# A three-stage pipeline on one core: TensorE's order at the turn and in the middle of a step, with VectorE's to match

## The chip, the cores and the metric

The kernel runs on one core of a Trainium2 chip. The metric is device time in microseconds (us) of one execution, as a median over runs. A core has five engines that work through queues of their own, in order: TensorE (matmuls, into the eight banks of PSUM), VectorE (DVE), ScalarE (ACT), GpSimd (POOL) and SyncE (SP, which only starts transfers here). They wait for one another by semaphores.

## The reference

Eight batches of 128 rows by 512 columns pass through two layers, each a gated attention and a gated feed-forward part (FFN). Cut to what matters:

```python
x = x + tanh(g_xattn[0]) * autocorrelation(layernorm(x), ctx, ctx)        # stage A
x = x + tanh(g_ffn[0])   * ffn_block_max(layernorm(x), c1, c2, w1, w2t)   # stage B
x = x + tanh(g_xattn[1]) * latent_attention(layernorm(x), ctx, ...)       # stage C
x = x + tanh(g_ffn[1])   * head_ffn(layernorm(x), up, down, perm)         # stage D

# A: corr = ifft(fft(q) * conj(fft(k))).real over 128 positions; the nine largest delays of each
#    channel; softmax over them; a weighted sum of v shifted by each delay
# B: inter = x @ c1.T @ c2.T (512 -> 16 -> 1792); in each block of 32 columns the largest one is kept;
#    h = relu(x @ w1.T) at those columns only; out = h @ w2t
# C: 16 heads; queries from 64 latents, keys and values from 32 latents of the context; softmax
# D: per head gelu(x[:, perm] @ up) @ down, put back in the old order
```

## The kernel before

The Fourier transforms of stage A are matmuls with tables. Stage B works in four chunks of hidden columns (512, 512, 512, 256); its large matmuls run in three passes over numbers split in a high and a low part.

The batches run through A, B and C as a software pipeline. Step t, for t = 0 to 8, holds stage A of batch t, stage B of batch t - 1 and stage C of batch t - 2, where these exist: the flags `a`, `b` and `c` in the code. Steps 2 to 7 hold all three. Step 8 has no stage A. Stage D needs rows of all batches in the order of `perm`: the result of each batch is stored in scratch memory, and GpSimd gathers rows from there, first for batches 0 to 5 during step 8. Stage D itself and stage C of the last batch follow in `last_step`.

The order of the work on each engine is written out by hand: the `step` functions of TensorE, VectorE, ScalarE and GpSimd list calls, and each call begins with the semaphores that it waits for. A call that has to wait holds up all that stands behind it on its engine.

Lines that come up below, with the function that issues them:

- TensorE: L773 four (or two) transposes, in `ffn_T`, `attention_T`, `hidden_T`, `probs_T`, `weights_T`, `attended_T`, `result_T`, to be told apart by what they read; L795 `context_coefficients` (two context transforms, j = 0 and 1); L800 `query_coefficients`; L809 `correlations`; L831 `weight_coefficients` (two weight transforms); L836 `mixed` (four matmuls); L850 `gate_1`; L859 `gate_2` of a chunk; L869 `hidden` of a chunk (12 matmuls); L889 `ffn_out`; L905 `latents`; L915 `queries`; L949 `attended`.
- VectorE: L1173 and L1175 statistics (`first_stats` for stage A, and inside the residuals for the others); L1179 the normalisations (`first_normalise` writes `xn`, the second one FFN's input `ffn`, the third one `x2n`, `head_normalise` writes `x3n` in `probs_all`); L1241 `gate_low`; L1332 `transposed_low`; L1186 `corr_products`; L1193 to L1205 `top_nine`; L1253 to L1262 `mask` of a chunk; L1270 `masked_hidden` of a chunk; L1284 `keys_low`; L1232 `first_residual`.
- ScalarE: L583 and L585 the two copies of `ffn_T`; L590 `gate_high`, which writes `r_s`; L606 to L614 the copies of the latents (L610 writes `cq`, the input of `queries`); L579 writes `wT`, the input of the weight transforms; L649 the copy of `result`, with a store behind it.
- GpSimd: L452 and L454, one small addition and one power, for the root of each normalisation.

Three dependences matter. `hidden` of chunk 0 waits for all three of b_xT, the last of which is `transposed_low`, and that stands behind `gate_low` on VectorE. `hidden_T(q)` waits for `masked_hidden(q)`. And the correlations wait for `corr_products`, which needs the query transform:

```python
            def hidden(q, s):
                pe.wait_ge(*b_h.upto(s, q))
                pe.wait_ge(*b_xT.upto(s))
            def correlations(s):
                pe.wait_ge(*a_xc.upto(s))
                pe.wait_ge(*a_kf.upto(s, 2))
```

## Time and profile before

| what | value |
|---|---|
| median of 3 runs | 418.97 us (418.71 to 419.32) |
| the profiled execution, its own time | 418.94 us |
| its span, from the first instruction to the last | 417.1 us |
| busy in the span: TensorE, VectorE, ScalarE, GpSimd | 91%, 78%, 51%, 19% |
| mean granted TensorE clock | 0.992 |

The profile is of one execution. All times in its rows are us from the start of the span. A busy share counts an engine's instructions alone, and a busy TensorE is not TensorE at its peak: matmuls overlap, and the ends of their rows are modelled. The next row's start is therefore a better measure of how long a group holds TensorE than the row's own length.

### The profile page before, as it was taken

To read this page: it belongs to the slowest core of one execution; us is meant where nothing else is said; L and a number is where in the kernel's file an instruction comes from. 1 tells how busy PE (TensorE), PEld (TensorE's weight loads), DVE (VectorE), ACT (ScalarE), POOL (GpSimd) and SP (SyncE) were. 2 spreads that over 40 slices of the span, in tenths; PEclk is the share of its full clock that TensorE was granted. 3 is DMA by queue.
4 is the path that set the end of the run, shared out by engine and by line. 5 is a ranking of instruction groups with operands and counts; after the bars stand their busy time and mean duration, and the time that the engine had idled before them with its cause. 6 is when DMAs were issued, how large, how long until landed. Compare 5 with 4: busy or idle time off the path is not lost.

```text
span 417.1 us, 7441 instructions
## 1 busy us (share of the span) xinstructions
PE 381.6 (91%) x2684; PEld 276.5 (66%) x2690; DVE 325.0 (78%) x733; ACT 211.3 (51%) x593; POOL 79.4 (19%) x104
## 2 busy tenths in 40 slices
PE   6897889999999999999999999999999899998961
PEld 3335665787768777886688678867787578764540
DVE  3857895899689987998799879996999687546631
ACT  5646521646174716481556246642755244469551
POOL 1286644100110011000200020003000140022153
PEclk9999999999999999999999999999999999999996
DMA  8865300020012001010102010201010373022132
GB/s 290 307 202 196 127 2 25 1 78 2 10 41 74 4 0 52 25 53 2 51 2 75 2 50 3 77 0 50 2 27 2 131 259 115 2 64 77 64 124 80
DMA packets 19172, 28.67 MB, mean 69 GB/s; under 512 B 1728, under 2 KB 10944, under 8 KB 19136
## 3 DMA queue, kind: packets, MB, share of 16 engines
q1 hardware_dynamic: 9552, 17.50, 12.5%
q0 software_dynamic: 1616, 6.42, 4.3%
q10 hardware_dynamic: 7968, 4.26, 3.2%
q8 instruction: 22, 0.36, 0.4%
q14 instruction: 14, 0.11, 0.1%
HBM read 22.02 MB, written 6.29 MB: 68 GB/s over the span
## 4 chain that ended last, share of the span: by engine, by line
PE 43%; DVE 34%; ACT 11%; issue 8%; POOL 1%; DMA 1%; ACTq 0%; DVEq 0%; SPq 0%; POOLq 0%
PE bank L889 9%; PE bank L773 7%; PE bank L836 6%; PE bank L869 5%; DVE ffn L1270 3%; PE bank L831 3%; ACT probs_all L633 3%; PE bank L972 3%; DVE eq L1255 3%; DVE kmax L1260 3%; DVE eq L1262 2%; DVE work L1186 2%; DVE bmax L1253 2%; PE bank L795 2%; DVE work L1198 2%
## 5 line engine op out<-in xcount | busy, mean ns | idle before, releaser
L452 POOL TENSOR_TENSOR vare<-mv,eps 128x1 f32<-128x1 f32 x32 | 7.3, 229 | 285.3 <-DVE mv L1175 285.3
L633 ACT ACTIVATE probs_all<-bank,nsmax 128x128 f32<-128x128 f32 x128 | 45.2, 389 | 24.0 <-DVE nsmax L1291 24.0
L596 ACT ACTIVATE hT_hi<-bank 128x512 fp32r<-128x512 f32 (+1 forms) x32 | 17.4, 545 | 75.6 <-PE bank L773 75.6
L889 PE MATMUL bank<-w_hi,hT_hi 128*128 128x512 f32 x112 | 35.4, 432 | 0.8 <-ACT hT_hi L596 0.6
L869 PE MATMUL bank<-w_hi,x1T_hi 128*128 128x512 f32 (+1 forms) x128 | 34.5, 392 | 0.3 <-DVE x1T_lo L1332 0.3
L869 PE MATMUL bank<-w_lo,x1T_hi 128*128 128x512 f32 (+1 forms) x128 | 31.4, 367 | 0.0
L889 PE MATMUL bank<-w_lo,hT_hi 128*128 128x512 f32 x112 | 31.4, 396 | 0.0
L889 PE MATMUL bank<-w_hi,hT_lo 128*128 128x512 f32 x112 | 31.3, 395 | 0.0
L869 PE MATMUL bank<-w_hi,x1T_lo 128*128 128x512 f32 (+1 forms) x128 | 31.2, 366 | 0.0
L836 PE MATMUL bank<-work,inv 128*128 128x512 f32 x64 | 28.9, 594 | 0.5 <-DVE work L1224 0.5
L633 ACT ACTIVATION_READ_ACCUMULATOR probs_all<-bank,nsmax 128x1 f32 x128 | 29.4, 229 | 0.0
L773 PE MATMUL bank<-ident,ffn 128*128 128x128 f32 x144 | 22.8, 276 | 6.5 <-DVE ffn L1270 6.3
L773 PE MATMUL bank<-ident,probs_all 128*128 128x128 f32 x192 | 26.9, 275 | 0.9 <-ACT probs_all L633 0.8
L1339 DVE TENSOR_TENSOR hT_lo<-bank,hT_hi 128x512 fp32r<-128x512 f32 (+1 forms) x32 | 19.9, 622 | 8.1 <-ACT hT_hi L596 8.0
L889 PEld LDWEIGHTS bank<-w_hi,hT_hi 128*128 128x128 f32 x112 | 19.9, 189 | 8.6 <-issue 4.1
L773 PEld LDWEIGHTS bank<-ident,probs_all 128*128 128x128 f32 x192 | 22.1, 140 | 5.3 <-ACT probs_all L633 2.1
L869 PEld LDWEIGHTS bank<-w_lo,x1T_hi 128*128 128x128 f32 x128 | 22.5, 189 | 4.3
L773 PEld LDWEIGHTS bank<-ident,ffn 128*128 128x128 f32 x144 | 17.1, 140 | 12.2 <-DVE ffn L1270 8.9
L869 PEld LDWEIGHTS bank<-w_hi,x1T_lo 128*128 128x128 f32 x128 | 22.4, 188 | 4.2
L869 PEld LDWEIGHTS bank<-w_hi,x1T_hi 128*128 128x128 f32 x128 | 20.6, 189 | 5.9 <-issue 3.6
L889 PEld LDWEIGHTS bank<-w_hi,hT_lo 128*128 128x128 f32 x112 | 21.0, 188 | 5.3 <-DVE hT_lo L1339 0.4
L889 PEld LDWEIGHTS bank<-w_lo,hT_hi 128*128 128x128 f32 x112 | 21.1, 188 | 5.0
(174 smaller groups left out, 862.3 us busy)
## 6 DMA issues: line engine op xcount, KB each, us to landing
probs_all<-in_w SPq DMA_DIRECT2D x8, 512.0 KB, 3.9
scratch<-probs_all ACTq DMA_DIRECT2D x14, 256.0 KB, 2.3
ctx_in<-in_ctx SPq DMA_DIRECT2D x8, 256.0 KB, 3.4
x_and_x<-in_x SPq DMA_DIRECT2D x8, 256.0 KB, 3.6
q_and_va<-in_ctx_t SPq DMA_DIRECT2D x8, 256.0 KB, 2.6
x_and_x2n<-in_w SPq DMA_DIRECT2D x3, 512.0 KB, 5.6
q_and_va<-in_w SPq DMA_DIRECT2D x3, 512.0 KB, 4.4
probs_all<-in_c2r SPq DMA_DIRECT2D x2, 448.0 KB, 6.9
```

The source lines that it names most:

```text
L596: act.activation(hT_hi[:, 0:n], bank[4][:, 0:n], ACT.Copy).then_inc(b_hT.sem, 1)
L633: e = act.activation(pr[:, k % 2, r, :], bank[k][:, r * P:(r + 1) * P], ACT.Exp, bias=nsmax[:, r, k:k + 1], accum_out=sums[:, r, k:k + 1])
L773: m = pe.transpose(dst[:, k * P:(k + 1) * P], src[:, k * P:(k + 1) * P], ident[:])
L831: pe.matmul(bank[1 - j][:], fwd[:, 2 + j, :], wT, start=True, stop=True).then_inc(a_wf.sem, 1)
L836: m = pe.matmul(bank[1][:], inv[:, 2 + j, :], xo[:, j, :], start=j == 0, stop=j == 3)
L869: m = pe.matmul(bank[6][:, 0:n], x[:, k, :], w[:, k, k0:k0 + n], start=j == 0, stop=j == len(passes) - 1)
L889: m = pe.matmul(bank[7][:], x[:, k * P:(k + 1) * P], w[:, k0 // P + k, :], start=q == 0 and j == 0, stop=q == nq - 1 and j == len(passes) - 1)
L972: m = pe.matmul(up_bank(r)[:, cols], up[g][rows, r, :], rhs[rows, :], start=True, stop=True)
L1255: dve.tensor_tensor(blocks(eq[:, 0:n]), blocks(bank[5][:, 0:n]), wide(bmax), ALU.is_equal)\
L1260: dve.tensor_reduce(kmax[:, 0:nb], blocks(key[:, 0:n]), AX, ALU.max).then_inc(b_kmax.sem, 1)
L1270: dve.scalar_tensor_tensor(out=h[:, 0:n], in0=bank[6][:, 0:n], scalar=0.0, in1=eq[:, 0:n], op0=ALU.max, op1=ALU.mult).then_inc(b_h.sem, 1)
L1339: dve.tensor_tensor(hT_lo[:, 0:n], bank[4][:, 0:n], hT_hi[:, 0:n].bitcast(F32), ALU.subtract)\
```

## The change

No instruction is added to the computation and none is taken out. Calls are put in another order on all four engines.

- **The turn, TensorE.** `ffn_T` comes ahead of the second result transposes: `result_T(1)` of batch t - 3 is moved from the end of step t - 1 to behind `ffn_T` in step t. `gate_1` stands between the two context transforms. `hidden(0)` goes directly behind `gate_2(0)`, and the latents behind it.
- **The middle, TensorE.** `hidden_T(2)` goes behind `weight_coefficients` and `attended`.
- **VectorE.** `first_stats` of the next batch goes ahead of the second normalisation, `first_normalise` of the next batch from the next step to just ahead of the third normalisation. `masked_hidden(0)` goes ahead of `keys_low`. In step 1, `top_nine` is cut in two, and `masked_hidden(1)` stands between the parts.
- **ScalarE** makes the result's second copy and store behind FFN's copies of the next step. **GpSimd** computes the first root behind the second one.

```diff
@@ GpSimd, step @@
                 elif a:
-                    if t > 1:
-                        inverse_root(0, a_ln, a_rstd, t)
-                    else:
+                    if t == 1:
...
                 if 0 < t < NB:
                     inverse_root(1, b_ln, b_rstd, t)
+                if 0 < t < NB - 1:
+                    inverse_root(0, a_ln, a_rstd, t + 1)
                 if b:
                     inverse_root(2, c_ln, c_rstd, t - 1)
@@ ScalarE, step @@
                 if b:
                     ffn_T(sb_)
+                if t >= 3:
+                    result(1, t - 3, False)
                 if b:
                     gate_high(sb_)
...
-                if c:
-                    result(1, sc, not a)
                 if not a:
+                    result(1, sc, True)
                     gelu(0, 2, 4)
@@ TensorE, step @@
                 if b:
                     ffn_T(sb_)
+                if t >= 3:
+                    result_T(1, t - 3)
                 if a and t != 1:
-                    context_coefficients(sa)
+                    context_coefficients(sa, (0,) if c else (0, 1))
                 if b:
                     gate_1(sb_)
                 if t == 1:
                     query_coefficients(sa)
+                if a and c:
+                    context_coefficients(sa, (1,))
                 if c:
                     attention_T(sc)
                 if b:
                     gate_2(0, sb_)
+                    hidden(0, sb_)
                 if c:
                     latents(sc)
                 if b:
-                    hidden(0, sb_)
                     gate_2(1, sb_)
...
-                if b:
-                    hidden_T(2, sb_)
                 if a:
                     weight_coefficients(sa)
                 if c:
                     attended(sc)
                 if b:
+                    hidden_T(2, sb_)
                     hidden(3, sb_)
...
                     head_up(0)
-                if c:
                     result_T(1, sc)
@@ VectorE @@
             def first_normalise(s, par):
+                dve.wait_ge(*a_q.upto(s - 1))
                 normalise(0, xn[:], x_in[par], a_rstd, a_xn, s)
...
-                if a and t != 1:
-                    first_normalise(sa, par)
+                if t == 0:
+                    first_normalise(0, 0)
                 if b:
                     mask(0, sb_)
+                if b:
+                    masked_hidden(0, sb_)
                 if c:
                     keys_low(sc)
-                if b:
-                    masked_hidden(0, sb_)
...
                 if a and t != 1:
+                    top_eight(sa)
                     top_nine(sa)
                 if b:
                     hidden_low(0, sb_)
                 if t == 1:
+                    top_eight(sa)
+                if b:
+                    masked_hidden(1, sb_)
+                if t == 1:
                     top_nine(sa)
-                if b:
-                    masked_hidden(1, sb_)
...
                 if c:
                     head_normalise(sc)
+                if 0 < t < NB - 1:
+                    first_stats(t + 1, 1 - par)
                 if a:
                     second_normalise(sa, par)
...
                 if 0 < t < NB - 1:
-                    first_stats(t + 1, 1 - par)
+                    first_normalise(t + 1, 1 - par)
                 if b:
                     third_normalise(sb_)
```

Three places as the engines' queues hold them. First TensorE at the turn into a step t = 3 to 7, before: `probs_all` is the result that is transposed, `ffn` FFN's normalised input, `x_and_x2n` the third one, `c_s` the gating weights.

```order
L773 MATMUL bank<-ident,probs_all 128x128 x4
L773 MATMUL bank<-ident,ffn 128x128 x4
L795 MATMUL bank<-ctx_in,fwd 128x512 x2
L850 MATMUL bank<-ffn,c 128x128 x4
L773 MATMUL bank<-ident,x_and_x2n 128x128 x4
L859 MATMUL bank<-c_s,r_s 128x512
L905 MATMUL bank<-x_and_x2n,wq 32x128 x2
L905 MATMUL bank<-q_and_va,wkv 32x128
...
L869 MATMUL bank<-w_hi,x1T_hi 128x512 x4
```

The same place now (lines are one higher in this file):

```order
L774 MATMUL bank<-ident,ffn 128x128 x4
L774 MATMUL bank<-ident,probs_all 128x128 x4
L796 MATMUL bank<-ctx_in,fwd 128x512
L851 MATMUL bank<-ffn,c 128x128 x4
...
L774 MATMUL bank<-ident,x_and_x2n 128x128 x4
L860 MATMUL bank<-c_s,r_s 128x512
L870 MATMUL bank<-w_hi,x1T_hi 128x512 x4
...
L906 MATMUL bank<-x_and_x2n,wq 32x128 x2
```

FFN's transposes changed places with the result's, `gate_1` (L851) parts the two context transforms, of which the second is among the rows left out, and the first FFN chunk (L870) stands ahead of the latents (L906).

Second, TensorE in the middle, before: `work` holds stage A's tables and weights, `ffn` the masked hidden values of chunk 2.

```order
L773 MATMUL bank<-ident,work 128x128 x4
L773 MATMUL bank<-ident,probs_all 128x128 x8
L773 MATMUL bank<-ident,ffn 128x128 x4
L831 MATMUL bank<-work,fwd 128x512 x2
L949 MATMUL bank<-probs_all,q_and_va 32x128 x16
L869 MATMUL bank<-w_hi,x1T_hi 128x256 x4
```

And now:

```order
L774 MATMUL bank<-ident,work 128x128 x4
L774 MATMUL bank<-ident,probs_all 128x128 x8
L832 MATMUL bank<-work,fwd 128x512 x2
L950 MATMUL bank<-probs_all,q_and_va 32x128 x16
L774 MATMUL bank<-ident,ffn 128x128 x4
L870 MATMUL bank<-w_hi,x1T_hi 128x256 x4
```

The four transposes of `ffn` moved behind the weight transforms and `attended`.

Third, VectorE from the end of one step to the mask of the next, before: `bn` and `mv` are statistics, `r_s` the split output of `gate_1`.

```order
L1276 SCALAR_TENSOR_TENSOR x_and_x2n<-bank,tgate,x_and_x 128x512
L1173 BN_STATS bn<-x_and_x2n 128x6
L1175 BN_AGGR mv<-bn 128x2
L1173 BN_STATS bn<-x_and_x 128x6
...
L1179 TENSOR_SCALAR x_and_x2n<-x_and_x2n,mv,rstd 128x512
L1241 TENSOR_TENSOR r_s<-bank,r_s 32x128 x2
L1332 TENSOR_TENSOR x1T_lo<-bank,x1T_hi 128x512
L1179 TENSOR_SCALAR xn<-x_and_x,mv,rstd 128x512
L1253 TENSOR_REDUCE bmax<-bank 128x16
```

And now:

```order
L1282 SCALAR_TENSOR_TENSOR x_and_x2n<-bank,tgate,x_and_x 128x512
L1176 BN_STATS bn<-x_and_x2n 128x6
L1178 BN_AGGR mv<-bn 128x2
L1182 TENSOR_SCALAR xn<-x_and_x,mv,rstd 128x512
L1182 TENSOR_SCALAR x_and_x2n<-x_and_x2n,mv,rstd 128x512
L1247 TENSOR_TENSOR r_s<-bank,r_s 32x128 x2
L1338 TENSOR_TENSOR x1T_lo<-bank,x1T_hi 128x512
L1259 TENSOR_REDUCE bmax<-bank 128x16
```

The normalisation that writes `xn` now stands ahead of the third one, and the statistics for it are gone from here to an earlier place.

## Rows read from the trace of the kernel before

**Rows 1.** The page's first part: busy us, share of the span, instructions.

```profile
PE 381.6 (91%) x2684; PEld 276.5 (66%) x2690; DVE 325.0 (78%) x733; ACT 211.3 (51%) x593; POOL 79.4 (19%) x104
```

**Rows 2.** Busy us by engine in six stretches, steps 2 to 7: sum, then means.

```profile
sum 260.03, PE 254.22 PEld 192.60 DVE 228.31 ACT 131.95 POOL 20.44; mean PE 42.37 PEld 32.10 DVE 38.05 ACT 21.99 POOL 3.41
```

**Rows 3.** Timeline of TensorE, the turn into step 6: start, us, what, idle before.

```profile
245.38 1.88 PE L795 MATMUL bank<-ctx_in,fwd 128*128 128x512 f32 x4
247.10 1.05 PE L850 MATMUL bank<-ffn,c 128*128 128x128 f32 x8
...
249.14 0.50 PE L859 MATMUL bank<-c_s,r_s 128*128 128x512 f32 x1 [0.48 <-DVE r_s L1241]
249.57 0.30 PE L905 MATMUL bank<-x_and_x2n,wq 128*32 128x128 f32 x2
...
250.57 1.20 PE L869 MATMUL bank<-w_hi,x1T_hi 128*128 128x512 f32 x4
...
253.47 0.41 PE L859 MATMUL bank<-c_s,r_s 128*128 128x512 f32 x1
```

**Rows 4.** Timeline of VectorE and ScalarE, the same turn.

```profile
247.41 0.55 DVE L1179 TENSOR_SCALAR x_and_x2n<-x_and_x2n,mv,rstd 128x512 f32<-128x512 f32 x1 [0.21 <-POOL rstd L454]
...
248.50 0.59 DVE L1241 TENSOR_TENSOR r_s<-bank,r_s 32x128 fp32r<-32x128 f32 x2 [0.55 <-ACT r_s L590]
...
249.12 0.69 DVE L1332 TENSOR_TENSOR x1T_lo<-bank,x1T_hi 128x512 fp32r<-128x512 f32 x1
...
252.85 0.27 ACT L606 ACTIVATE ckv<-bank 32x128 f32<-32x128 f32 x1
...
253.59 0.58 DVE L1284 TENSOR_TENSOR kv_s<-ckv,kv_s 32x128 fp32r<-32x128 f32 x2
...
254.81 1.28 DVE L1186 TENSOR_TENSOR work<-bank,work 128x512 f32<-128x512 f32 x2
```

**Rows 5.** Timeline of TensorE, ScalarE and VectorE, the middle of step 6.

```profile
272.78 0.60 ACT L579 ACTIVATE work<-bank 128x512 f32<-128x512 f32 x1
...
274.04 0.66 PE L773 MATMUL bank<-ident,ffn 128*128 128x128 f32 x4 [0.42 <-DVE ffn L1270]
...
274.53 1.88 PE L831 MATMUL bank<-work,fwd 128*128 128x512 f32 x4
...
278.88 0.60 PE L773 MATMUL bank<-ident,x_and_x2n 128*128 128x128 f32 x4
...
279.31 3.60 PE L836 MATMUL bank<-work,inv 128*128 128x512 f32 x8
...
282.95 0.75 DVE L1232 SCALAR_TENSOR_TENSOR x_and_x<-bank,tgate,x_and_x 128x512 f32<-128x512 f32 x1 [0.70 <-PE bank L836]
```

**Rows 6.** Timeline of VectorE and GpSimd around the roots, end of step 5.

```profile
241.17 0.51 DVE L1179 TENSOR_SCALAR probs_all<-probs_all,mv,rstd 128x512 f32<-128x512 f32 x1
...
241.33 0.40 POOL L452 TENSOR_TENSOR vare<-mv,eps 128x1 f32<-128x1 f32 x1 [1.59 <-DVE mv L1175]
...
242.46 0.55 DVE L1179 TENSOR_SCALAR ffn<-x_and_x,mv,rstd 128x512 f32<-128x512 f32 x1 [0.78 <-POOL rstd L454]
...
246.48 0.19 POOL L452 TENSOR_TENSOR vare<-mv,eps 128x1 f32<-128x1 f32 x1 [4.13 <-DVE mv L1175]
```

**Rows 7.** Timeline of TensorE and VectorE in step 1, around chunk 1's transposes.

```profile
49.40 0.66 PE L773 MATMUL bank<-ident,ffn 128*128 128x128 f32 x4 [1.46 <-DVE ffn L1270]
...
50.72 0.69 DVE L1339 TENSOR_TENSOR hT_lo<-bank,hT_hi 128x512 fp32r<-128x512 f32 x1 [1.38 <-ACT hT_hi L596]
```

**Rows 8.** Timeline of TensorE and ScalarE in step 8, turn and middle.

```profile
337.24 1.19 PE L869 MATMUL bank<-w_hi,x1T_hi 128*128 128x512 f32 x4
...
338.10 0.27 ACT L610 ACTIVATE cq<-bank 64x128 f32<-64x128 f32 x1
...
357.31 0.60 PE L773 MATMUL bank<-ident,ffn 128*128 128x128 f32 x4
...
358.17 1.08 PE L949 MATMUL bank<-probs_all,q_and_va 128*32 128x128 f32 x32 [0.25 <-ACT probs_all L640]
```

More of the change, by code:

```diff
@@ L784, in keep_up, with context_coefficients @@
                     pe.matmul(bank[3][:, 0:src.shape[1]], src[:, 0:P], src[:], start=True, stop=True)
-            def context_coefficients(s):
+            def context_coefficients(s, js=(0, 1)):
                 if first(s):
@@ L789, in context_coefficients @@
                 pe.wait_ge(*s_c.upto(s))
-                for j in range(2):
+                for j in js:
                     if j == 0:
@@ L1187, in corr_products, with top_eight @@
                 m.then_inc(a_xc.sem, 1)
-            def top_nine(s):
+            def top_eight(s):
                 dve.wait_ge(*a_corr.upto(s))
@@ L1196, in top_nine @@
                 dve.tensor_scalar(nmx[:], mx[:, :, 0], -1.0, None, ALU.mult).then_inc(a_nmx.sem, 1)
+            def top_nine(s):
                 for n in range(CT):
@@ L1399, in step @@
                 if t == 1:
-                    top_nine(sa)
+                    top_eight(sa)
                 if b:
                     masked_hidden(1, sb_)
+                if t == 1:
+                    top_nine(sa)
                 if c:
```

## The prediction

> **What bounds the kernel now.** I read the busy table first: TensorE is busy 91% of the span and VectorE 78% [rows 1]. That does not say which of them ends last, so I then cut the span at the starts of the context transforms. Steps 2 to 7 are alike: six stretches of 43.34 us each on average (260.03 over 6), holding 42.37 of TensorE and 38.05 of VectorE [rows 2]. TensorE is nearly full, but it is also an in-order queue in which each short wait is lost. So I followed one step (t = 6, from 245.38) in the timeline, looking for TensorE's gaps and what ends them. There are two places.
>
> The first is the turn from one step to the next. `gate_2(0)` waits for VectorE's `gate_low` and starts at 249.14; the latents start at 249.57, the first FFN chunk only at 250.57 [rows 3]. The turn ends with VectorE's `corr_products` at 254.81, which releases the correlations [rows 4]. From there to the middle both engines run almost without a gap, so a tenth won or lost at `corr_products` is a tenth of the step.
>
> The second is the middle. TensorE waits until 274.04 for the masked hidden values of chunk 2 before it turns them, and only behind that come the weight transforms (L831, 274.53). Their input, the copy `wT`, has been ready since 273.38 (272.78 + 0.60) [rows 5]. At the end of the middle VectorE waits 0.70 us for the mixing matmuls before the first residual at 282.95 [rows 5]: there TensorE ends last.
>
> **The middle, new order.** Per step t = 2 to 7: the weight transforms no longer stand behind the hidden transposes and can start at 273.4 instead of 274.53, 1.1 us earlier. `attended` follows directly. The four transposes come back behind it and cost 0.43 (the four of `attended_T` at 278.88 to the next start at 279.31 [rows 5]), without a wait, since their input is then 2 us old. Net 0.65. Does VectorE let it through? It waits 0.70 at the residual, so 0.65 fits, just. What is late next is VectorE itself: another gain here would stop at about 0.1 more. **+0.65 a step**; bounds 0.3 (should `attended` have to wait for its own copies) and 0.75.
>
> **The turn.** Three moves act on it together, so I follow the new order from the same point.
> - FFN's transposes go ahead of the result transposes, the copy on ScalarE likewise, and `gate_1` stands between the two context transforms. The two take 1.72 together (245.38 to 247.10 [rows 3]), so `gate_1` and the copy `r_s` come at least 0.86 earlier. `gate_low` waited only 0.55 for `r_s` [rows 4]. So `r_s` stops being the last input, and `gate_low` now waits for VectorE itself, which first does the third normalisation.
> - `first_normalise` of the next batch is moved from behind `transposed_low` to just ahead of the third normalisation. Its 0.55 lies in the time in which POOL computes the root for that normalisation. But the trace shows what a normalisation does to POOL: with `head_normalise` on VectorE (241.17, 0.51 us) POOL's addition takes 0.40; behind a statistics instruction, as now at 246.48, it takes 0.19 [rows 6]. I take that 0.21: the third normalisation moves from 247.41 to 247.62.
> - Then, by the spacings of today: `gate_low` at 248.15 (0.53 behind), `transposed_low` 0.62 later, 0.69 long, done at 249.46 [rows 4]. The first chunk waits for it and starts at 249.5, 1.07 us earlier than today, since the latents no longer stand ahead of it. It takes 2.90 (250.57 to 253.47 [rows 3]), plus 0.1 for weights that were loaded ahead before; the latents behind it take 1.0 (249.57 to 250.57) and end at 253.5. ScalarE's copies of them can begin at 253.6; today they begin at 252.85 [rows 4]. `keys_low` follows 0.74 after their start (252.85 to 253.59), at 254.35, and `corr_products` another 0.61 later (half of 253.59 to 254.81, in which two such operations lie), at 254.95.
>
> Today that is 254.81. So TensorE's wait at `gate_2(0)` goes, the chunk and its masked values come over a microsecond earlier, and the turn still ends **0.1 later**, because the latents feed the keys, the keys stand in VectorE's queue ahead of `corr_products`, and the queries behind them on TensorE need the same copies. Bounds: 0.25 better (POOL not held, 0.21), 0.35 worse (copies or first weights later by a quarter).
>
> A page bears on the 0.21. The Trainium skill (SBUF — State Buffer, section Who interferes with whom) says that a two-port VectorE operation, which a scalar-operand one can be, holds the port pair that it shares with GpSimd for the whole instruction, and that the other engine blocks completely. The trace agrees that POOL is held up. By the rule POOL's 0.19 would start only behind `head_normalise` (241.68), ending at 241.87; the row ends at 241.73. By the rule's 0.14 more, six turns would cost 0.8 us more and the time would be 416.2; I keep the row.
>
> **Costless moves.** `first_stats` goes ahead of the second normalisation, where VectorE waits 0.78 for POOL's root [rows 6]; the two instructions take about that. Uncovered they would cost as much, some 0.8 a step. The result's second copy and store leave about 1 us later, behind FFN's two copies; the store is needed by POOL's gathers in step 8, whose data is first read at that step's end. `gate_high` now stands behind that store on ScalarE; its result is 0.3 us too early to matter, as above. The new wait of `first_normalise` is for a matmul of the step before, long done.
>
> **Step 1.** Masked hidden values of chunk 1 go ahead of 2.9 us of top-nine work. TensorE's wait of 1.46 for them at 49.40 goes, and most of VectorE's 1.38 for the copy behind it [rows 7]; ScalarE's split copies there keep a part. The weight transforms also go ahead of the transposes. Between 0.9 (VectorE alone) and 1.9; I take **+1.4**.
>
> **Step 8.** It has no batch in its first stage, so nothing covers the latents. Today they end on TensorE at 337.24 and the copied queries' input is ready at 338.37 (338.10 + 0.27), under the FFN chunk [rows 8]. Behind the chunk that 1.13 stands open but for one gating matmul of 0.2: 0.9 lost on TensorE, which bounds this step. And the transposes of chunk 2 at 357.31 lie today in the time before `attended` at 358.17, which waits for its own copies anyway [rows 8]; behind it they cost up to 0.43, I take 0.3. Sum **-1.2**, bounds 0.6 and 1.6.
>
> **Sum.** 6 x (0.65 - 0.1) = 3.3, plus 1.4, minus 1.2: 3.5 us. The profiled execution took 418.94 (a span of 417.1 and 1.84 around it, unchanged), 0.03 from the median of 418.97. Forecast: **415.4 us**. About 0.2%, 0.84 us, is what a measurement of this kernel can tell from no change.
>
> **The rivals.**
> - *The turn pays too.* If POOL is not held by `first_normalise`, each turn gains 0.1 instead of losing 0.1: 6 x 0.75 + 0.2 = 4.7, 414.2; with the upper bounds (0.25, and 1.9 in step 1) 413. For it: today's wait of `gate_low` is real. Against: rows 6, and that the chunk's early end frees nobody, as `corr_products` waits for the keys.
> - *VectorE takes it back.* If what TensorE wins in the middle finds VectorE late at the residual, or the turn loses its full 0.35 and the middle only wins 0.35, the six steps give 0 and only steps 1 and 8 count: +0.2, 418.7. For it: VectorE runs from `corr_products` to the middle without a gap. Against: the 0.70 wait.
> - *The latents end every turn as they end step 8 (slower).* There TensorE loses 0.9 because the queries wait for copies of latents that come behind the chunk. In the other steps one query transform (0.86) stands between, and it would have to be no cover, because the copies come that much later still. At 0.9 a turn: 6 x (0.65 - 0.9) + 0.2 = -1.3, 420.2. It decides from 0.82 a turn on (0.65 + (0.2 + 0.84) / 6). For it: my sum has the queries' input ready within 0.1 us of TensorE asking for it, so any delay passes in full. Against: 0.7 more than I count is needed, and no single row in the turn is that long on this path but the chunk itself.
>
> **How the numbers follow.** The forecast case 0.55, the turn pays 0.20, VectorE takes it back 0.14 (half of it within 0.2%), slower by the latents 0.08, others 0.03. That makes faster 0.81, the same 0.11, slower 0.08. The range of 413.0 to 418.0 reaches from the upper bounds of the turn and step 1 to six steps that give little; below it, the latents' case and about half of the third are left out, 0.2 in all with the tail of the second.
>
> **What would show it.** In the profile after: steps 2 to 7 about 42.8 us apart; the weight transforms right behind the copy `wT`, and no wait of TensorE for the masked values of chunk 2; VectorE's wait before the first residual nearly gone; POOL's addition for the third root at 0.40; a new wait of `keys_low` for ScalarE's latents copies of nearly 1 us, with `corr_products` no earlier against the turn's start; a new wait before the queries of about 0.9 in step 8. I am wrong if `corr_products` moves by more than 0.3 either way, or if the middle's 0.65 is met by a new wait on VectorE.

## The result, and the profile after

The changed kernel takes 418.2 us (median of 20 runs, 417.61 to 420.50), beside 419.48 for the kernel before (20 runs, 418.71 to 420.62). The ratio is 0.9976, with a 95% interval of 0.9967 to 0.9986: it is faster by 1.0 us (0.6 to 1.4), where I had forecast 3.5. The sign is right, the size is not, and 418.2 lies just above the range that ended at 418.0. The kernel before itself took 0.5 more in these runs than the 418.97 that the forecast stood on, so what has to be explained is the gain, not the whole distance from 415.4.

I compare the two traces at one mark, the start of the mixing matmuls (L836 before, L837 after). The stretch from one mark to the next is a step.

| from mark to mark, us | before | after | gain | forecast |
|---|---|---|---|---|
| step 1 (first mark to second) | 38.85 | 37.76 | 1.09 | 1.4 |
| steps 2 to 7, six in all | 260.55 | 258.76 | 1.79 | 3.3 |
| last mark to the end of the span | 94.35 | 95.85 | -1.50 | -1.2 |
| sum | | | 1.38 | 3.5 |

All three terms came out lower than forecast, but most is missing in the middle row: 0.30 a step instead of 0.55. The first mark itself comes 1.48 later in this one execution, at a lower clock of TensorE; that is told at the end, and it is no part of the change. The profiled execution took 419.11.

The page of the changed kernel, its first part (answers to [rows 1]) and its chain of work that ended last, by engine:

```profile
PE 385.4 (92%) x2690; PEld 275.6 (66%) x2690; DVE 325.6 (78%) x733; ACT 211.2 (51%) x593; POOL 81.0 (19%) x104
...
PE 73%; DVE 13%; issue 5%; ACT 4%; POOL 3%; DMA 1%; ACTq 0%; SPq 0%; DVEq 0%; POOLq 0%
```

The same chain in the page of the kernel before:

```profile
PE 43%; DVE 34%; ACT 11%; issue 8%; POOL 1%; DMA 1%; ACTq 0%; DVEq 0%; SPq 0%; POOLq 0%
```

The waits for VectorE and ScalarE went out of the chain, and TensorE's own work came in. That looks like a success, and in the middle it is one. The six stretches of the changed kernel, cut at the marks above (before: [rows 2], other marks of the same period), the first two and the sum:

```profile
62.59:105.83 43.24, 41.93 (x279) 31.02 (x280) 36.65 (x83) 21.04 (x66) 7.58 (x9) 1.00 0.07 25
105.83:148.95 43.12, 42.69 (x289) 31.88 (x288) 38.10 (x87) 22.13 (x68) 3.68 (x8) 1.00 0.10 32
...
sum 258.76, PE 255.31 PEld 190.40 DVE 227.06 ACT 131.70 POOL 25.95; mean PE 42.55 PEld 31.73 DVE 37.84 ACT 21.95 POOL 4.33
```

Columns: stretch, length, then the busy time of TensorE, its weight loads, VectorE, ScalarE and GpSimd, the granted clock, and the busy share and GB/s of the DMA engines. The middle of step 6 in the timeline of the changed kernel (answers to [rows 5]):

```profile
272.30 0.60 ACT L579 ACTIVATE work<-bank 128x512 f32<-128x512 f32 x1
...
272.98 1.96 PE L832 MATMUL bank<-work,fwd 128*128 128x512 f32 x4
...
274.87 1.08 PE L950 MATMUL bank<-probs_all,q_and_va 128*32 128x128 f32 x32
...
275.88 0.66 PE L774 MATMUL bank<-ident,ffn 128*128 128x128 f32 x4
...
278.24 3.60 PE L837 MATMUL bank<-work,inv 128*128 128x512 f32 x8
...
281.87 0.75 DVE L1238 SCALAR_TENSOR_TENSOR x_and_x<-bank,tgate,x_and_x 128x512 f32<-128x512 f32 x1 [0.40 <-PE bank L837]
```

The weight transforms start at 272.98, right behind the copy `wT` (272.30 + 0.60), and TensorE waits nowhere up to the mixing. From the start of the correlations to the mark it is 22.55 us, before 23.17: the middle gains 0.62. VectorE's wait for the mixing fell from 0.70 to 0.40.

The mark of the step before and the end of the turn on TensorE, in the timeline of the kernel before:

```profile
235.91 3.60 PE L836 MATMUL bank<-work,inv 128*128 128x512 f32 x8
...
256.14 2.05 PE L809 MATMUL bank<-inv,work 128*128 128x128 f32 x16
```

The turn into step 6 on TensorE, in the timeline of the changed kernel (answers to [rows 3]):

```profile
235.15 3.60 PE L837 MATMUL bank<-work,inv 128*128 128x512 f32 x8
...
244.60 1.02 PE L796 MATMUL bank<-ctx_in,fwd 128*128 128x512 f32 x2
245.46 1.05 PE L851 MATMUL bank<-ffn,c 128*128 128x128 f32 x8
246.35 1.02 PE L796 MATMUL bank<-ctx_in,fwd 128*128 128x512 f32 x2
...
248.08 0.50 PE L860 MATMUL bank<-c_s,r_s 128*128 128x512 f32 x1
248.89 1.16 PE L870 MATMUL bank<-w_hi,x1T_hi 128*128 128x512 f32 x4 [0.31 <-DVE x1T_lo L1338]
...
251.84 0.30 PE L906 MATMUL bank<-x_and_x2n,wq 128*32 128x128 f32 x2
...
255.26 0.60 PE L774 MATMUL bank<-ident,ffn 128*128 128x128 f32 x4
255.69 1.58 PE L810 MATMUL bank<-inv,work 128*128 128x128 f32 x12
```

And GpSimd, VectorE and ScalarE in the same turn (answers to [rows 4, 6]):

```profile
245.54 0.53 DVE L1182 TENSOR_SCALAR xn<-x_and_x,mv,rstd 128x512 f32<-128x512 f32 x1
245.70 0.41 POOL L452 TENSOR_TENSOR vare<-mv,eps 128x1 f32<-128x1 f32 x1 [2.79 <-DVE mv L1178]
...
246.85 0.55 DVE L1182 TENSOR_SCALAR x_and_x2n<-x_and_x2n,mv,rstd 128x512 f32<-128x512 f32 x1 [0.78 <-POOL rstd L454]
247.43 0.59 DVE L1247 TENSOR_TENSOR r_s<-bank,r_s 32x128 fp32r<-32x128 f32 x2
248.06 0.69 DVE L1338 TENSOR_TENSOR x1T_lo<-bank,x1T_hi 128x512 fp32r<-128x512 f32 x1
...
252.97 0.27 ACT L606 ACTIVATE ckv<-bank 32x128 f32<-32x128 f32 x1 [0.70 <-PE bank L906]
...
253.71 0.58 DVE L1290 TENSOR_TENSOR kv_s<-ckv,kv_s 32x128 fp32r<-32x128 f32 x2 [0.66 <-ACT kv_s L608]
...
254.32 1.29 DVE L1189 TENSOR_TENSOR work<-bank,work 128x512 f32<-128x512 f32 x2
```

Read it from the mark of the step before (235.91 before, 235.15 after). `gate_low` no longer waits and comes 0.31 earlier (12.28 behind the mark, before 12.59), the first chunk 0.92 earlier (13.74 against 14.66). But the third normalisation is 0.20 later (11.70 against 11.50), `keys_low` 0.88 later, `corr_products` 0.27 later (19.17 against 18.90) and the correlations 0.31 later (20.54 against 20.23). Each step gains 0.62 in the middle and pays 0.31 at the turn.

Which engine ends the turn has changed as well. Before, the correlations start 0.05 behind the end of `corr_products` (254.81 + 1.28 = 256.09), and no trace here shows a shorter distance: VectorE comes last, though TensorE is ready only about 0.02 earlier. In the changed kernel `corr_products` ends at 255.61, and TensorE, which has not waited since the first chunk, reaches the correlations 0.08 later, 0.43 behind the start of the transposes ahead of them (255.26). Now its own queue comes last.

Step 8 of the changed kernel on TensorE and ScalarE (answers to [rows 8]):

```profile
338.83 0.50 PE L860 MATMUL bank<-c_s,r_s 128*128 128x512 f32 x1
...
338.96 0.27 ACT L606 ACTIVATE ckv<-bank 32x128 f32<-32x128 f32 x1 [4.23 <-PE bank L906]
...
340.02 1.16 PE L916 MATMUL bank<-cq,wqk 128*128 128x128 f32 x8 [0.69 <-ACT cq L610]
...
357.91 1.08 PE L950 MATMUL bank<-probs_all,q_and_va 128*32 128x128 f32 x32 [0.69 <-ACT probs_all L640]
358.92 0.65 PE L774 MATMUL bank<-ident,ffn 128*128 128x128 f32 x4
```

The queries wait 0.69 for the copies of the latents. `attended` waits 0.69 for its own copies, and the transposes of chunk 2, which lay in that time before, now come behind it.

In step 1 the waits of [rows 7] are gone or small: TensorE turns chunk 1 without a wait, and VectorE waits 0.20 instead of 1.38 for the copy behind it. Timeline of the changed kernel:

```profile
49.32 0.60 PE L774 MATMUL bank<-ident,ffn 128*128 128x128 f32 x4
...
51.09 0.69 DVE L1345 TENSOR_TENSOR hT_lo<-bank,hT_hi 128x512 fp32r<-128x512 f32 x1 [0.20 <-ACT hT_hi L596]
```

### The profile page after: what moved, and what is told of

The parts are those of the page before. It is cut to its first block, busy times and chain, and to the rows that moved or that the text cites. A ratio compares the mean times of both kernels' runs of the same rounds, so it can differ in the third digit from the quotient of the medians.

```text
span 417.2 us, 7461 instructions
## 1 busy us (share of the span) xinstructions
PE 385.4 (92%) x2690; PEld 275.6 (66%) x2690; DVE 325.6 (78%) x733; ACT 211.2 (51%) x593; POOL 81.0 (19%) x104
## 4 chain that ended last, share of the span: by engine, by line
PE 73%; DVE 13%; issue 5%; ACT 4%; POOL 3%; DMA 1%; ACTq 0%; SPq 0%; DVEq 0%; POOLq 0%
PE bank L890 17%; PE bank L870 17%; PE bank L774 9%; PE bank L837 6%; PE bank L810 4%; PE bank L832 3%; PE bank L973 3%; PE bank L936 2%; PE bank L950 2%; PE bank L916 2%; PE bank L906 2%; PE bank L860 2%; DVE bn L1176 2%; PE bank L801 2%; DVE x1T_lo L1338 1%
## 5 line engine op out<-in xcount | busy, mean ns | idle before, releaser
L452 POOL TENSOR_TENSOR vare<-mv,eps 128x1 f32<-128x1 f32 x32 | 10.1, 316 | 281.9 <-DVE mv L1178 281.9
L870 PE MATMUL bank<-w_hi,x1T_hi 128*128 128x512 f32 (+1 forms) x128 | 33.9, 387 | 2.5 <-DVE x1T_lo L1338 2.5
L870 PE MATMUL bank<-w_lo,x1T_hi 128*128 128x512 f32 (+1 forms) x128 | 31.3, 367 | 0.0
L870 PE MATMUL bank<-w_hi,x1T_lo 128*128 128x512 f32 (+1 forms) x128 | 31.2, 366 | 0.0
L837 PE MATMUL bank<-work,inv 128*128 128x512 f32 x64 | 29.0, 596 | 0.9 <-DVE work L1230 0.9
L870 PEld LDWEIGHTS bank<-w_lo,x1T_hi 128*128 128x128 f32 x128 | 22.5, 189 | 4.3
L870 PEld LDWEIGHTS bank<-w_hi,x1T_lo 128*128 128x128 f32 x128 | 22.4, 188 | 4.2
L870 PEld LDWEIGHTS bank<-w_hi,x1T_hi 128*128 128x128 f32 x128 | 20.6, 189 | 6.9 <-issue 4.8
```

The source lines that it names most:

```text
L452: pool.tensor_tensor(vare[:, n, :], mv[:, n, 1:2], eps[:], ALU.add).then_inc(done.sem, 1)
L837: m = pe.matmul(bank[1][:], inv[:, 2 + j, :], xo[:, j, :], start=j == 0, stop=j == 3)
L870: m = pe.matmul(bank[6][:, 0:n], x[:, k, :], w[:, k, k0:k0 + n], start=j == 0, stop=j == len(passes) - 1)
```

## The experiments

My theory after the traces: the middle is worth what I thought; two of the turn's moves cost time each (`first_normalise` ahead of the third normalisation, and the latents behind the first chunk); and the third move, FFN's transposes first with `gate_1` between the context transforms, gives nothing in steps 2 to 7, as something else ends the turn. The rivals were that one move alone has the whole cost, or that step 8 or the middle holds the missing time. Times are medians; each ratio is to runs of the kernel before on the same chip at the same time, whose median stood at 419.5 for the first four, 419.7 for the next three, 419.1 for the last two. Step 1 and steps 3 to 7 (their mean) are read from mark to mark:

| kernel | us | ratio, 95% interval | step 1 | a step, 3 to 7 |
|---|---|---|---|---|
| before | | | 38.85 | 43.42 |
| changed | 418.20 | 0.9976, 0.9967 to 0.9986 | 37.76 | 43.10 |
| e1, latents first | 416.27 | 0.9929, 0.9912 to 0.9946 | 37.75 | 43.03 |
| e2, `first_normalise` back | 416.73 | 0.9932, 0.9918 to 0.9946 | 37.75 | 42.92 |
| e3, both back | 415.05 | 0.9894, 0.9877 to 0.9911 | 37.78 | 42.80 |
| e4, middle alone | 415.32 | 0.9900, 0.9884 to 0.9917 | 38.36 | 42.80 |
| e5, step 8 as before | 416.73 | 0.9929, 0.9916 to 0.9943 | 37.75 | 43.14 |
| e6, copies split | 413.33 | 0.9850, 0.9835 to 0.9866 | 37.73 | 42.54 |
| e7, queries first too | 412.71 | 0.9833, 0.9820 to 0.9847 | 37.72 | 42.45 |
| e8, turn alone | 421.67 | 1.0065, 1.0046 to 1.0085 | 38.25 | 43.73 |
| e9, split in the old turn | 414.88 | 0.9888, 0.9873 to 0.9904 | 38.36 | 42.73 |

### e1: the latents ahead of the first chunk again

The edit to the changed kernel (TensorE, then VectorE):

```diff
                 if b:
                     gate_2(0, sb_)
-                    hidden(0, sb_)
                 if c:
                     latents(sc)
                 if b:
+                    hidden(0, sb_)
                     gate_2(1, sb_)
...
-                if b:
-                    masked_hidden(0, sb_)
                 if c:
                     keys_low(sc)
+                if b:
+                    masked_hidden(0, sb_)
```

> The changed kernel with one move undone: the latents stand ahead of the first FFN chunk again, and keys_low ahead of masked_hidden(0). Theory: the turn's loss of 0.33 us a step has two parts, 0.2 from first_normalise holding POOL ahead of the third normalisation and about 0.1 from the latents behind the chunk. Then corr_products comes only 0.1 a step earlier than in the changed kernel, since the chain third normalisation, its transposes, six context copies, latents copies, keys still starts 0.2 late; step 8 gets back 1.1. Sum: 1.7 faster than the changed kernel, 3.0 faster than before. Rival: the latents are the one cause of the turn's loss. Then the whole 0.3 a step comes back, 2.9 with step 8, 4.2 faster than before.

Measured: 3.0 faster than before (2.3 to 3.7), as the theory had it, not the rival's 4.2. A step gains only 0.07 on the changed kernel; the rest is step 8, where the span's end comes 94.7 behind the last mark instead of 95.85. So the latents behind the chunk cost 0.07 a step while `first_normalise` stands early, and 1.1 once.

### e2: first_normalise behind transposed_low again

```diff
-                if t == 0:
-                    first_normalise(0, 0)
+                if a and t != 1:
+                    first_normalise(sa, par)
...
-                if 0 < t < NB - 1:
-                    first_normalise(t + 1, 1 - par)
```

> The changed kernel with one move undone: first_normalise stands behind transposed_low again (its statistics stay early). Theory: POOL's addition for the third root takes 0.19 again instead of 0.41, all of the turn comes 0.2 earlier, 1.2 in six steps: 2.5 faster than before. Rival (the latents are the one cause): the 0.2 is lost in the wait for the latents' copies, the time is that of the changed kernel, 1.3 faster than before.

Measured: 2.85 faster (2.3 to 3.4); the theory's 2.5 lies inside, the rival's 1.3 outside. GpSimd and VectorE in the turn into step 5, timeline of this kernel:

```profile
200.99 0.19 POOL L452 TENSOR_TENSOR vare<-mv,eps 128x1 f32<-128x1 f32 x1 [2.79 <-DVE mv L1178]
...
201.92 0.55 DVE L1182 TENSOR_SCALAR x_and_x2n<-x_and_x2n,mv,rstd 128x512 f32<-128x512 f32 x1 [1.00 <-POOL rstd L454]
```

GpSimd's addition is 0.19 long again instead of 0.41, and the third normalisation comes 11.48 behind the mark, not 11.70. VectorE now stands idle for 1.00 there, and the step is still 0.18 shorter: time that VectorE had saved was paid back by the normalisation that waits for GpSimd.

### e3: both back

The edits of e1 and e2 together.

> Both of these moves undone at once. Theory: the turn is as long as in the kernel before (corr_products 10.3 us behind the end of the last ffn_out), the middle still gives 0.62 a step, step 1 about 1.1, and step 8 loses only the 0.4 of its transposes: 4.4 faster than before. Rival (the latents are the one cause): the same time as with the latents alone moved back.

Measured: 4.45 faster (3.7 to 5.2). Together the two moves cost 0.30 a step; undone one at a time they gave back 0.07 and 0.18. VectorE, ScalarE and TensorE in the turn into step 5, timeline of this kernel:

```profile
202.04 0.59 DVE L1247 TENSOR_TENSOR r_s<-bank,r_s 32x128 fp32r<-32x128 f32 x2
...
206.91 0.27 ACT L606 ACTIVATE ckv<-bank 32x128 f32<-32x128 f32 x1
...
207.65 0.58 DVE L1290 TENSOR_TENSOR kv_s<-ckv,kv_s 32x128 fp32r<-32x128 f32 x2 [0.61 <-ACT kv_s L608]
...
208.87 1.28 DVE L1189 TENSOR_TENSOR work<-bank,work 128x512 f32<-128x512 f32 x2
...
209.52 0.60 PE L774 MATMUL bank<-ident,ffn 128*128 128x128 f32 x4
210.21 2.05 PE L810 MATMUL bank<-inv,work 128*128 128x128 f32 x16
```

Here is the other half of the puzzle. `gate_low` does not wait any more, but `corr_products` comes 18.89 behind the mark, where it was in the kernel before (18.90). The 0.55 that VectorE won at `gate_low` [rows 4] is lost again at `keys_low`, 0.61, for ScalarE's copies of the latents. They start without a wait of their own behind six context copies. Here VectorE ends the turn: the correlations start 0.69 behind the transposes ahead of them, which hold TensorE for 0.43 in the changed kernel, and 0.06 behind the end of `corr_products`.

### e4: the middle alone

The edit to the kernel before; in step 8 the old order stays:

```diff
-                if b:
+                if b and not a:
                     hidden_T(2, sb_)
                 if a:
                     weight_coefficients(sa)
                 if c:
                     attended(sc)
+                if b and a:
+                    hidden_T(2, sb_)
                 if b:
                     hidden(3, sb_)
```

> The kernel before with one move alone: the transposes of chunk 2 behind the weight transforms and attended, in steps 1 to 7 (step 8 keeps its order). Theory: 0.62 a step in six steps, 3.7, and up to 0.4 in step 1: 3.9 faster than before. Rival (VectorE takes it back): what TensorE wins comes back as a wait on VectorE, under 1 us.

Measured: 4.2 faster (3.5 to 4.9), with steps of 42.80, the same as e3. So one moved call gives all that the new order wins in steps 2 to 7, and more than three times the whole change's gain; with the two costly moves undone, the rest of the turn's new order gives nothing. In step 1 it gives 0.49 (38.36); the rest of the change gives the other 0.60 (e8, 38.25). That this is the cut of the top nine is argued from the wait that went (1.38 to 0.20 on VectorE), as no run makes the cut alone.

### e5: step 8 alone as before

```diff
                 if b:
                     gate_2(0, sb_)
+                if c and not a:
+                    latents(sc)
+                if b:
                     hidden(0, sb_)
-                if c:
+                if c and a:
                     latents(sc)
...
+                if b and not a:
+                    hidden_T(2, sb_)
                 if a:
                     weight_coefficients(sa)
```

`keys_low` is moved alike on VectorE.

> The changed kernel, with step 8 alone in the order of before: its latents and keys_low ahead of the first FFN chunk's work, and its hidden_T(2) ahead of attended; steps 0 to 7 as changed. My theory: step 8 loses 1.5 us by the change, 1.1 before the queries (the latents stand open behind the chunk) and 0.4 before the end (the four transposes come behind attended), so this kernel is about 2.7 us faster than the kernel before, 1.5 more than the changed kernel; the stretch from the last mixing to the end of the span comes back from 95.85 to about 94.35. Rival: the loss seen in step 8 is hidden by the tail behind it, where other work sets the end; then the time is that of the changed kernel, about 1.2 faster than before.

Measured: 3.0 faster (2.4 to 3.5); the theory had 2.7, the rival 1.2. From the last mark to the end of the span it is 94.4 again. The loss of step 8 is real, and nothing behind it hides it.

### e8: the turn alone

```diff
+                if b:
+                    hidden_T(2, sb_)
                 if a:
                     weight_coefficients(sa)
                 if c:
                     attended(sc)
                 if b:
-                    hidden_T(2, sb_)
                     hidden(3, sb_)
```

> The changed kernel with the middle alone in the order of before (hidden_T(2) ahead of the weight transforms and of attended in every step); the turn, the latents behind the first chunk and step 1's split of the top nine as changed. My theory: middle and turn add up, so what is left is the turn's 0.31 later in each of steps 2 to 7 (1.9), step 8's latents behind the chunk (1.1) and step 1's split (0.6 earlier): 2.4 slower than the kernel before, about 421.9 against 419.5, steps 2 to 7 at 43.7. Rival: the turn costs the 0.1 a step of my forecast, and the rest of the missing time is the middle's: then 0.6 + 1.1 - 0.6, 1.1 slower, steps at 43.5.

Measured: 2.7 slower (1.9 to 3.6), steps of 43.73, as the theory said; the rival's 1.1 is outside. Its six stretches, the sum:

```profile
sum 262.44, PE 256.36 PEld 190.30 DVE 227.57 ACT 131.31 POOL 25.47; mean PE 42.73 PEld 31.72 DVE 37.93 ACT 21.88 POOL 4.25
```

262.44 against 260.55 before: the turn by itself costs 1.9 in six steps, and the middle (43.73 to 43.10) gives the same 0.62 beside either turn. The two halves of the change add up.

### e6 and e7: ScalarE's context copies split, then the queries first

If ScalarE's six context copies hold up the latents, three of them can go behind. e6 starts from e3 with step 8's `hidden_T(2)` in its old place:

```diff
                 if a:
-                    context_copies(sa, (1,) if t == 1 else (0, 1))
+                    context_copies(sa, (1,) if t == 1 else (0,) if c else (0, 1))
...
                 if c:
                     latents(sc)
+                if a and c:
+                    context_copies(sa, (1,))
                 if b:
                     hidden_T(0, sb_)
```

> The changed kernel with both turn moves undone (latents and keys_low ahead of the first chunk, first_normalise behind transposed_low), step 8's hidden_T(2) ahead of attended, and, new, ScalarE's latents copies between the two halves of the six context copies in steps 2 to 7 instead of behind all six. My theory: in steps 2 to 7 the turn is bound by ScalarE's six context copies, behind which the latents copies, the keys and corr_products wait; with three of them moved behind the latents copies the keys are ready 1.8 us earlier, and corr_products is then bound by the query transform, 0.25 a step earlier: 1.5 us, and 0.4 for step 8, beyond the 4.45 of the kernel with both moves undone, so about 6.3 faster than before. Rival: ScalarE's copies do not set the end of the turn (VectorE's or TensorE's own queue does); then only step 8's 0.4 comes, about 4.9 faster.

Measured: 6.3 faster (5.6 to 6.9), the theory's number. Timeline of e6, VectorE and ScalarE, the turn into step 5:

```profile
204.52 0.27 ACT L606 ACTIVATE ckv<-bank 32x128 f32<-32x128 f32 x1
...
206.51 0.58 DVE L1295 TENSOR_TENSOR kv_s<-ckv,kv_s 32x128 fp32r<-32x128 f32 x2
...
208.04 1.29 DVE L1194 TENSOR_TENSOR work<-bank,work 128x512 f32<-128x512 f32 x2 [0.22 <-PE bank L803]
```

The copies of the latents come 15.11 behind the mark instead of 16.93, `keys_low` has no wait, and `corr_products` waits for the query transform (L803). e7 puts that transform ahead of the gating of chunk 1:

```diff
                 if b:
                     hidden(0, sb_)
-                    gate_2(1, sb_)
                 if a and t != 1:
                     query_coefficients(sa)
+                if b:
+                    gate_2(1, sb_)
```

> As the kernel with the split context copies, and in addition the query transform stands ahead of gate_2(1) on TensorE, so that VectorE's corr_products can start earlier. My theory: corr_products comes about 0.2 earlier, but TensorE's own queue up to the correlations holds the same work, so a step gains 0.1 at most: 0 to 0.6 us more than the kernel with the split copies, 6.3 to 6.9 faster than before. Rival: VectorE's chain from corr_products on still sets the step's pace; then each step gains the whole 0.2, 1.4 us more, about 7.7 faster than before.

Measured: 7.0 faster (6.4 to 7.6); 0.6 more than e6 beside it (the medians), the upper end of the theory and less than half of the rival's 1.4. Timeline of e7, VectorE and TensorE:

```profile
207.66 1.29 DVE L1195 TENSOR_TENSOR work<-bank,work 128x512 f32<-128x512 f32 x2
...
209.25 1.95 PE L812 MATMUL bank<-inv,work 128*128 128x128 f32 x16
```

`corr_products` is 0.24 earlier than in e6 (18.39 behind the mark against 18.63), the correlations not at all (19.98 against 19.99): TensorE comes to them from its own queue. The 0.09 that a step gains on e6 lies behind their start, where the 16 correlations hold TensorE for 1.70 (209.25 to 210.95) instead of 1.79 (209.40 to 211.19). In the stretches of e7 a step of 42.45 holds 42.19 of TensorE. At 412.7 us this is the fastest kernel of the study, 1.7% ahead of the kernel before.

### e9: the same split in the turn of before

The kernel e4 with the edits of e6 and e7, so that FFN's transposes, `gate_1`, the normalisation and the statistics stay in the old order.

> The kernel before with the new middle (steps 1 to 7), and in the turn only ScalarE's context copies split around the latents copies and the query transform ahead of gate_2(1); FFN's transposes, gate_1 and the statistics stay as before. My theory: in the turn of before VectorE has no wait behind gate_low, so earlier keys free nothing: its 0.54 wait for the ScalarE copy r_s sets corr_products, and the kernel is as fast as the one with the middle alone, 4.2 faster than before, steps 2 to 7 at 42.8. By this the changed turn is worth 0.35 a step, but only once the copies behind it are split. Rival: the split and the early query do it by themselves, whatever the order ahead of them: steps at 42.45, about 6.3 faster.

Measured: 4.7 faster (4.0 to 5.3), steps of 42.73; the theory had 42.80 and 4.2, the rival 42.45 and 6.3. Timeline of e9, VectorE, the turn into step 5:

```profile
204.20 0.59 DVE L1246 TENSOR_TENSOR r_s<-bank,r_s 32x128 fp32r<-32x128 f32 x2 [0.54 <-ACT r_s L590]
...
209.24 0.58 DVE L1289 TENSOR_TENSOR kv_s<-ckv,kv_s 32x128 fp32r<-32x128 f32 x2
...
210.45 1.28 DVE L1191 TENSOR_TENSOR work<-bank,work 128x512 f32<-128x512 f32 x2
```

In the old turn the keys are never waited for, so early copies free nothing; `gate_low`'s wait of 0.54 stands. TensorE waits 0.48 for `gate_low` behind it (204.85) and then not at all up to the correlations (211.82), so earlier keys could not bring these forward either. Split copies and an early query transform give 0.07 a step in the old turn (42.80 to 42.73) and 0.35 in the new one (42.80 to 42.45). The new order ahead of them (FFN's transposes, `gate_1` and the statistics early) is worth 0.28 a step (42.73 to 42.45), but only with the copies split. That is where the gain of that order had gone in e3: from the wait for `r_s` to the wait for the keys.

## Why the prediction was wrong

**The step that failed** is the turn's term, 0.1 later a turn: it measured 0.31. `corr_products` came 0.27 later behind the mark, not 0.14 (which I rounded to 0.1), and the correlations came 0.31 later. My own sign of being wrong, 0.3 at `corr_products`, was too wide to catch it. One piece of it was right: GpSimd's addition took 0.41 (forecast 0.40) and the third normalisation came 0.20 later (forecast 0.21); undoing that move gives 0.18 to 0.23 a step (e2 and e1 to e3). What was mis-sized is the sum of spacings behind it, taken from the old order: from the normalisation to `corr_products` I had 7.33 (247.62 to 254.95), measured 7.47. The largest piece is the start of the first chunk, 0.14 behind `transposed_low` (248.06 + 0.69 to 248.89) where I had 0.04.

The path was wrong at its end, too. I followed VectorE to `corr_products` and did not add up TensorE's own queue, which now comes last in all six turns (0.43 from the transposes to the correlations in each). The first chunk starts 13.74 behind the mark, where the latents started 13.66 behind it before (249.57 [rows 3]), and from there to the correlations the same calls take 6.80 instead of 6.57, without a wait. The gating matmul of chunk 1, now behind the latents, holds TensorE for 0.34 (252.84 to 253.18; before 253.47 to 253.71, 0.24), the queries for 0.91 (254.03 to 254.94; before 254.57 to 255.38, 0.81), and the first chunk for 2.95 instead of 2.90, where I had added 0.1 for its first weights. Why the first two take longer no run shows. The 0.08 and the 0.23 are the whole 0.31.

Six turns at 0.31 instead of 0.1 are 1.3 us of the 2.1 that the traces' sum of 1.38 lies below my 3.5. I had named 0.35 as the worse bound of the turn, for copies or first weights that come later, and that is nearly what it was; I took the value in the middle.

**The middle**: 0.62 forecast as 0.65; here the reasoning holds, and e4 and e8 show it with and without the rest. Behind the start of the correlations the weight transforms come 1.10 earlier (17.29 for 18.39), and the four transposes hold TensorE for 0.41 (275.88 to 276.29). That VectorE lets it through holds as well, but my margin for it was wrong: its wait at the residual should nearly have gone, and 0.40 is left, as VectorE's own way there from the start of `corr_products` got shorter too (27.15, before 27.44). VectorE is not the next to be late: in e7, whose step is 0.65 shorter still, it waits there for 0.52.

**The costless moves** were free, taken together: VectorE's wait of 0.78 for the second root is filled by the early statistics, and e3, which keeps them early, has the same step as e4, which does not.

**Step 1** gave 1.09 for 1.4. The bounds of 0.9 and 1.9 hold it; by e4 the transposes give 0.49 of it, and the rest of the change, most likely the cut of the top nine, the other 0.60.

**Step 8** cost 1.50 for 1.2, inside the bounds: 1.1 by the latents (I had 0.9) and 0.4 by the transposes (0.3; the full 0.43 was in my text as the upper bound). Against e5 the first chunk starts 0.91 earlier behind the mark (13.53 and 14.44) and the queries 1.11 later (18.67 and 17.56): between them lie the latents' 1.0, the new wait of 0.69 (I had written about 0.9) and 0.33 in the chunk and around the gating matmul of chunk 1, which I had not counted. TensorE in step 8 of e5, whose mark is at 320.44:

```profile
334.88 1.19 PE L870 MATMUL bank<-w_hi,x1T_hi 128*128 128x512 f32 x4
...
338.00 1.05 PE L916 MATMUL bank<-cq,wqk 128*128 128x128 f32 x8
```

**The rivals.** The one nearest in time, "VectorE takes it back" at 418.7, had the turn's loss almost right (0.35) but a middle of 0.35, which is refuted by e4. "The turn pays too" fell with the 0.41 on GpSimd. The slower one needed 0.82 a turn, more than twice what was measured.

**The rule on GpSimd.** VectorE's `xn` runs from 245.54 to 246.07, and GpSimd's addition beside it ends at 246.11. The Trainium skill (SBUF — State Buffer, section Who interferes with whom) says that a two-port VectorE operation, which one with scalar operands can be, holds the port pair shared with GpSimd for the whole instruction, and that the other engine blocks completely. By that the addition's 0.19 would start at 246.07 and end at 246.26. It ended 0.15 earlier, so the row was the better price here. The traces of all kernels give the same price: an addition that starts while VectorE normalises takes 0.40 to 0.48 and ends 0.03 to 0.06 behind the normalisation; any other takes 0.18 to 0.20.

## What to carry to other kernels

When a reorder removes a wait on an in-order engine, follow that engine to its next wait before counting the gain: here 0.55 won at `gate_low` was paid as 0.61 at `keys_low` (e3), and it became worth having only when the copies behind that wait were moved as well. Add up the other engine's queue to the same meeting point, too: in the changed kernel TensorE's own came last. Try the moves of a large reorder one at a time: one of them alone brought more than three times the whole, and two were losses. A sum of many spacings taken from the old order can come out short: here it did, by 0.14 on VectorE.

## What the runs showed of the hardware that I had not expected

TensorE fell to the lower of its clock levels for some microseconds in single executions. The stretch of step 0 with the first correlations, in the profiled execution of the changed kernel (the seventh number is the granted clock):

```profile
10.30:13.70 3.40, 3.33 (x17) 3.30 (x18) 2.18 (x2) 1.31 (x2) 0.00 (x0) 0.55 1.05 401
```

And in that of the kernel before:

```profile
10.30:13.70 3.40, 3.07 (x21) 2.19 (x21) 2.73 (x6) 2.25 (x4) 0.00 (x0) 1.00 1.05 397
```

0.55 is close to 1.2 GHz of 2.4. The same 16 correlations took 3.50 us instead of 2.02. In both executions TensorE had stood idle for 1.43 just before, at the same 10.37, and the code of step 0 up to there is unchanged. e9's profiled execution shows the same at 0.57, the eight other experiments' 1.00 in that stretch. e2's shows it elsewhere, in step 8:

```profile
333.20:336.60 3.40, 3.40 (x10) 2.65 (x9) 2.51 (x5) 0.00 (x0) 2.75 (x3) 0.50 0.42 107
```

There the first chunk took 4.52 (332.76 to 337.28) instead of the 2.95 of the changed kernel, whose order in step 8 is the same, and the execution took 418.56 where e2's median is 416.73. TensorE had waited 1.06 and 0.32 shortly before, but so it had in the changed kernel, at full clock. So it is a difference of one execution and not of a kernel, but it is 1.5 us, more than the change itself. It is why I compare the traces from mark to mark and not by their ends.
